# First attention of a two-layer graph network: ScalarE scales five of eight units in place in PSUM, VectorE adds them onto the context one step later

### What is the reference?

```python
q = (x @ Wq.T + bq).reshape(B, N, H, Dh).transpose(0, 2, 1, 3)
k = (x @ Wk.T + bk).reshape(B, N, H, Dh).transpose(0, 2, 1, 3)
v = (x @ Wv.T + bv).reshape(B, N, H, Dh).transpose(0, 2, 1, 3)
kc = k.reshape(B, H, Nc, CHUNK, Dh)          # CHUNK = 256, Nc = 8
vc = v.reshape(B, H, Nc, CHUNK, Dh)
scores = jnp.einsum('bhnd,bhjcd->bhnjc', q, kc) / sqrt(Dh)
scores = jnp.clip(scores, -10.0, 10.0)
scores = jnp.where(mask == 0, -10.0, scores)
attn = jax.nn.softmax(scores, axis=-1)       # over the 256 keys of a chunk
ctx = jnp.einsum('bhnjc,bhjcd->bhnd', attn, vc)   # the eight chunks are added up
```

### What does the change do?

ScalarE now scales units 1, 2, 4, 5 and 7 of each group, in place in `o_ps`. VectorE adds each of them onto the context in one operation that reads PSUM, writes unit 0 in one operation as a product with the broadcast reciprocal, and scales and adds units 3 and 6 in four pieces as before. The end of a unit on VectorE stands one step later (unit u-3 instead of u-2, still behind the mask), the buffers `scaled` and the three adds of a group are gone, and one semaphore `evicted` frees `o_ps` and releases the store.

```diff
@@ -481,7 +481,8 @@
     AHEAD = MASK_AHEAD + S_RING
     ACT_LAG = MASK_AHEAD + EVICT_LAG
     assert BODY_UNITS % P_RING == 0 and NCH % O_RING == 0 and AHEAD < P_RING and PAIR_COUNT > 2
-    assert EVICT_LAG == 2 and O_RING == 4 and NCH % 2 == 0 and NCH // 2 == 4
+    BY_SCALAR = (1, 2, 4, 5, 7)
+    assert EVICT_LAG + 1 < O_RING and 0 not in BY_SCALAR
     with ExitStack() as ctx:
         sb, ps, sem = allocators(nc, ctx, "attend0")
 
@@ -495,7 +496,6 @@
         rest = [sb(f"rest{i}", [P, KT, QG], F16) for i in range(P_RING)]
         inverse = [sb(f"inverse{i}", [P, QT], F32) for i in range(O_RING)]
         context = [sb(f"context{i}", [P, QT, DH], F32) for i in range(2)]
-        scaled = [sb(f"scaled{i}", [P, NCH // 2, QT, DH], F32) for i in range(2)]
         s_ps = [ps(f"s_ps{i}", [P, KT, QG], F32) for i in range(S_RING)]
         o_ps = [ps(f"o_ps{i}", [P, QT, P], F32) for i in range(O_RING)]
 
@@ -507,10 +507,8 @@
         rest_ready = sem("rest_ready")
         probs_free = sem("probs_free")
         inverse_ready = sem("inverse_ready")
-        even_evicted = sem("even_evicted")
-        odd_evicted = sem("odd_evicted")
-        partly_summed = sem("partly_summed")
-        summed = sem("summed")
+        scaled = sem("scaled")
+        evicted = sem("evicted")
         context_stored = [sem(f"context_stored{i}") for i in range(2)]
         sp_held = sem("sp_held")
         block = ctx.enter_context(nc.Block())
@@ -555,7 +553,7 @@
                 sp.dma_start(whole[i][:].rearrange("p t d -> p (t d)"), v_at).then_inc(v_loaded[i], DMA)
 
             def store_group(b, h, g):
-                hold(sp, summed, 2 + NQ * (H * b + h) + g + 1, sp_held)
+                hold(sp, evicted, O_RING + NCH * (NQ * (H * b + h) + g + 1), sp_held)
                 dst = s.ctx[bass.ds(b, 1), g * QG:(g + 1) * QG, h * DH:(h + 1) * DH]
                 sp.dma_start(dst.rearrange("o (t p) d -> p (o t) d", p=P), context[g % 2][:]
                              ).then_inc(context_stored[g % 2], DMA)
@@ -603,7 +601,7 @@
                     pe.wait_ge(probs_ready, BODY_UNITS * it + u + 1)
                 else:
                     pe.wait_ge(rest_ready, rest_count(it, u))
-                pe.wait_ge((even_evicted, odd_evicted)[u % 2], BODY_UNITS // 2 * it + u // 2 + 1)
+                pe.wait_ge(evicted, BODY_UNITS * it + u + 1)
                 upper = probs[u % P_RING][:].bitcast(BF16)
                 for t in range(QT):
                     to = o_ps[u % O_RING][:, t, :]
@@ -641,31 +639,27 @@
                 nc.scalar.activation(probs[u % P_RING][:], probs[u % P_RING][:], ACT.Exp, bias=c.exp_bias[:],
                                      scale=SCALE).then_inc(probs_ready, 1)
 
-            def evict_even(it, u):
-                group, j = u // NCH, u % NCH
+            def scale(it, u):
                 act.wait_ge(inverse_ready, BODY_UNITS * it + u + 1)
-                if j == 0:
-                    act.wait_ge(summed, GROUPS * it + group + 1)
                 for t in range(QT):
-                    last = nc.scalar.activation(scaled[group % 2][:, j // 2, t, :], o_ps[u % O_RING][:, t, 0:DH],
-                                                ACT.Identity, scale=inverse[u % O_RING][:, t:t + 1])
-                last.then_inc(even_evicted, 1)
+                    place = o_ps[u % O_RING][:, t, 0:DH]
+                    last = nc.scalar.activation(place, place, ACT.Identity, scale=inverse[u % O_RING][:, t:t + 1])
+                last.then_inc(scaled, 1)
 
             def step(it, u, first):
                 exponentiate(it, u)
                 at = (it, u - ACT_LAG) if u >= ACT_LAG else (it - 1, u - ACT_LAG + BODY_UNITS)
-                if at[1] % 2 == 0 and (u >= ACT_LAG or not first):
-                    evict_even(*at)
-
-            act.sem_inc(even_evicted, 2)
+                if at[1] % NCH in BY_SCALAR and (u >= ACT_LAG or not first):
+                    scale(*at)
+
             for u in range(BODY_UNITS):
                 step(0, u, first=True)
             with act.Fori(1, PAIR_COUNT) as it:
                 for u in range(BODY_UNITS):
                     step(it, u, first=False)
             for u in range(BODY_UNITS - ACT_LAG, BODY_UNITS):
-                if u % 2 == 0:
-                    evict_even(PAIR_COUNT - 1, u)
+                if u % NCH in BY_SCALAR:
+                    scale(PAIR_COUNT - 1, u)
 
         @block.vector
         def _(dve):
@@ -684,60 +678,53 @@
                 dve.wait_ge(probs_free, P_RING + BODY_UNITS * it + u + 1)
                 nc.vector.reciprocal(inverse[u % O_RING][:], o_ps[u % O_RING][:, :, DH]).then_inc(inverse_ready, 1)
 
-            def evict_odd(it, u):
+            def scaled_count(it, u):
+
+                group, j = u // NCH, u % NCH
+                return len(BY_SCALAR) * (GROUPS * it + group) + sum(other <= j for other in BY_SCALAR)
+
+            def evict(it, u):
+                count = BODY_UNITS * it + u
                 group, j = u // NCH, u % NCH
                 i = group % 2
-                dve.wait_ge(inverse_ready, BODY_UNITS * it + u + 1)
-                if j > 1:
-                    dve.wait_ge(odd_evicted, BODY_UNITS // 2 * it + u // 2 + 2)
+                if j > 0:
+                    dve.wait_ge(evicted, O_RING + count)
                 elif not (isinstance(it, int) and it == 0 and group < 2):
                     dve.wait_ge(context_stored[i], DMA * (NQ * it + group // 2))
+                parts = o_ps[u % O_RING][:, :, 0:DH]
+                if j in BY_SCALAR:
+                    dve.wait_ge(scaled, scaled_count(it, u))
+                    nc.vector.tensor_tensor(context[i][:], parts, context[i][:], ALU.add).then_inc(evicted, 1)
+                    return
+                dve.wait_ge(inverse_ready, count + 1)
+                if j == 0:
+                    nc.vector.tensor_tensor(context[i][:], parts,
+                                            inverse[u % O_RING][:].unsqueeze(2).to_broadcast([P, QT, DH]), ALU.mult
+                                            ).then_inc(evicted, 1)
+                    return
                 for t in range(QT):
-                    part, factor = o_ps[u % O_RING][:, t, 0:DH], inverse[u % O_RING][:, t:t + 1]
-                    if j == 1:
-                        last = nc.vector.tensor_scalar(context[i][:, t, :], part, factor, None, ALU.mult)
-                    else:
-                        last = nc.vector.scalar_tensor_tensor(out=context[i][:, t, :], in0=part, scalar=factor,
-                                                              in1=context[i][:, t, :], op0=ALU.mult, op1=ALU.add)
-                last.then_inc(odd_evicted, 1)
-
-            def add_even(it, group, stage):
-                i = group % 2
-                if stage == 0:
-                    dve.wait_ge(even_evicted, 2 + NCH // 2 * (GROUPS * it + group + 1))
-                    nc.vector.tensor_tensor(scaled[i][:, 0:2], scaled[i][:, 0:2], scaled[i][:, 2:4], ALU.add
-                                            ).then_inc(partly_summed, 1)
-                elif stage == 1:
-                    dve.wait_ge(partly_summed, 2 * (GROUPS * it + group) + 1)
-                    nc.vector.tensor_tensor(scaled[i][:, 0], scaled[i][:, 0], scaled[i][:, 1], ALU.add
-                                            ).then_inc(partly_summed, 1)
-                else:
-                    dve.wait_ge(partly_summed, 2 * (GROUPS * it + group) + 2)
-                    dve.wait_ge(odd_evicted, 2 + NCH // 2 * (GROUPS * it + group + 1))
-                    nc.vector.tensor_tensor(context[i][:], context[i][:], scaled[i][:, 0], ALU.add
-                                            ).then_inc(summed, 1)
-
-            def finish_unit(it, u, first):
-                group, j = u // NCH, u % NCH
-                if u % 2:
-                    evict_odd(it, u)
-                elif j > 0 and group > 0:
-                    add_even(it, group - 1, j // 2 - 1)
-                elif j > 0 and not first:
-                    add_even(it - 1, GROUPS - 1, j // 2 - 1)
+                    last = nc.vector.scalar_tensor_tensor(out=context[i][:, t, :], in0=parts[:, t],
+                                                          scalar=inverse[u % O_RING][:, t:t + 1],
+                                                          in1=context[i][:, t, :], op0=ALU.mult, op1=ALU.add)
+                last.then_inc(evicted, 1)
+
+            def behind(it, u, lag, first):
+
+                if u >= lag:
+                    return it, u - lag
+                return None if first else (it - 1, u - lag + BODY_UNITS)
 
             def step(it, u, first, last):
-                at = (it, u - EVICT_LAG) if u >= EVICT_LAG else (it - 1, u - EVICT_LAG + BODY_UNITS)
-                behind = u >= EVICT_LAG or not first
-                if behind:
-                    invert(*at)
+                to_invert = behind(it, u, EVICT_LAG, first)
```

(17 more changed lines are left out.)

### What does the profiler show before the change?

The page is one execution under the profiler, slowest core; times in us unless marked ns, Lnnn a source line. Parts: engine busy times, 40 slices in busy tenths (PEclk is TensorE's granted clock), DMA queues, the critical chain, the costliest instruction groups (busy, mean ns, idle before and its releaser), DMA issues. The chain is left out here.

```text
span 4174.9 us, 161302 instructions
## 1 busy us (share of the span) xinstructions
PE 3671.8 (88%) x66772; PEld 2780.0 (67%) x66772; DVE 3561.0 (85%) x7034; ACT 3028.9 (73%) x4441; POOL 1989.5 (48%) x1128
## 2 busy tenths in 40 slices
PE   7988799888899888898888998995898988988986
PEld 4555456555555555565555666884898988988886
DVE  5666699999999999999999998783888988988986
ACT  3333478777777777777777785774988888888885
POOL 1111489888898888888888994331000000000000
PEclk9999999999999999999999998998998999999998
DMA  6777412212122122221221214654212122122122
GB/s 212 228 230 228 144 35 62 62 35 61 38 60 62 35 62 47 51 60 39 58 60 38 62 36 153 219 196 144 70 51 91 43 84 91 55 71 91 55 71 63
DMA packets 360116, 370.72 MB, mean 89 GB/s; under 512 B 157552, under 2 KB 324592, under 8 KB 353264
## 3 DMA queue, kind: packets, MB, share of 16 engines
q1 hardware_dynamic: 359408, 360.31, 29.1%
HBM read 222.89 MB, written 137.36 MB: 86 GB/s over the span
## 5 line engine op out<-in xcount | busy, mean ns | idle before, releaser
L763 POOL TENSOR_TENSOR attend_rest<-attend_probs 128x1024 f16<-128x1024 f32 x896 | 1762.5, 1996 | 295.8 <-ACT attend_probs L641 293.0
L641 ACT ACTIVATE attend_probs<-attend_probs,const_exp_bias 128x1024 f32<-128x1024 f32 x1024 | 1180.8, 1153 | 505.4 <-DVE attend_probs L678 505.3
L678 DVE SCALAR_TENSOR_TENSOR attend_probs<-attend_s_ps,layer_clip_mask 128x1024 f32<-128x1024 f32 x1024 | 1220.6, 1192 | 48.1 <-issue 27.0
L1457 PE MATMUL attend_acc<-attend_high,attend_positive 128*128 128x65 bf16 x8192 | 1080.9, 196 | 108.7 <-DVE attend_negative L1542 81.3
L1457 PE MATMUL attend_acc<-attend_low,attend_negative 128*128 128x65 f16 x8192 | 1080.6, 197 | 19.5 <-issue 19.5
L1457 PE MATMUL attend_acc<-attend_high,attend_negative 128*128 128x65 bf16 x8192 | 1080.9, 196 | 14.5 <-issue 14.3
L1457 PE MATMUL attend_acc<-attend_low,attend_positive 128*128 128x65 f16 x8192 | 1081.0, 196 | 4.8 <-issue 4.8
L1489 ACT ACTIVATE attend_sign<-attend_src_row,attend_factors 128x2048 int8<-128x2048 f32 x512 | 987.7, 1989 | 118.6 <-DVE attend_positive L1537 103.4
L619 PEld LDWEIGHTS attend_o_ps<-attend_values,attend_probs 128*128 128x128 bf16 x7168 | 662.7, 98 | 434.4 <-issue 377.0
L1457 PEld LDWEIGHTS attend_acc<-attend_high,attend_positive 128*128 128x128 fp8e4 x8192 | 823.0, 100 | 126.4 <-issue 123.7
L1457 PEld LDWEIGHTS attend_acc<-attend_low,attend_negative 128*128 128x128 fp8e4 x8192 | 815.2, 100 | 16.0 <-issue 15.7
(11 more groups left out here) (135 smaller groups left out, 6316.3 us busy)
## 6 DMA issues: line engine op xcount, KB each, us to landing
attend_src_row<-src_rows SPq DMA_DIRECT2D x32, 1024.0 KB, 5.3
v_ones<-finish_v SPq DMA_DIRECT2D x16, 1072.0 KB, 8.3
attend_value_rows<-v_ones SPq DMA_DIRECT2D x32, 536.0 KB, 3.5
v_split<-project_v_out SPq DMA_DIRECT2D x32, 520.0 KB, 3.0
v_whole<-project_v_sum SPq DMA_DIRECT2D x32, 520.0 KB, 4.8
attend_values<-v_split SPq DMA_DIRECT2D x32, 520.0 KB, 7.0
attend_whole<-v_whole SPq DMA_DIRECT2D x32, 520.0 KB, 8.0
project_x_in<-in_x SPq DMA_DIRECT2D x32, 512.0 KB, 5.9
```

The costliest lines, as they stand in the source:

```text
L641: nc.scalar.activation(probs[u % P_RING][:], probs[u % P_RING][:], ACT.Exp, bias=c.exp_bias[:], scale=SCALE).then_inc(probs_ready, 1)
L678: nc.vector.scalar_tensor_tensor(out=probs[u % P_RING][:], in0=s_ps[u % S_RING][:], scalar=-RAW_CLIP, in1=c.clip_mask[:, KT * j:KT * (j + ...
L763: nc.gpsimd.tensor_tensor(rest[u % P_RING][:], p[:], p[:].bitcast(BF16)[:, :, 1::2], ALU.subtract).then_inc(rest_ready, 1)
L1457: mm = nc.tensor.matmul(to[:, side * DV:(side + 1) * DV], matrices[side][:, j2, cols], part[:, side, j, :], start=first, stop=False, skip_ ...
```

### How long did it take before?

| | |
|---|---|
| median of 3 runs | 4172.07 us (4167.02 to 4176.34) |
| the profiled execution | 4176.68 us, span 4174.9 us |
| TensorE matmul busy | 3671.8 us (88%) |
| VectorE busy | 3561.0 us (85%) |
| ScalarE busy | 3028.9 us (73%) |
| GpSimd busy | 1989.5 us (48%) |
| mean granted TensorE clock | 0.95 |

### Faster or slower?

Faster: a run takes 0.51% less time than it did.

The changed kernel takes 4153.31 us in the median of six runs (4146.57 to 4161.91), against 4174.18 us for the kernel before in six runs on the same chip (4167.02 to 4181.55). The ratio is 0.9949, with a 95% interval of 0.9936 to 0.9962: 21 us, or 0.5%, faster. The profiled execution took 4146.57 us, its span is 4144.7 us, 30 us under the one before.

What follows compares the result with a forecast made beforehand. VectorE bounds the first attention; after the change its loop with ScalarE sums to 14.69 us a group (3.93 + 5.30 + 1.56 + 2.85 + 1.05) against 14.73, gaining 5 us over 128 groups: 4165 us, range 4090 to 4235.

Steps and rivals of the forecast that it cites:

- VectorE's own work falls by 1.5 us a group, to 13.2: First attention: two piecewise evictions and three adds leave VectorE, six PSUM operations come; alone this would give 190 us.
- a loop of mask, exponential, scaling and add: First attention: VectorE waits for ScalarE's scaling, itself behind an exponential needing VectorE's newest mask; nearly the whole gain is lost.
- The loop was put at 14.69 us a group: Steady group of eight units in the first attention: 14.69 us against 14.73 before, leaving 128 x 0.04, 5 us.
- the sum: Loop time per group: mask passes 3.93, exponentials 5.30, scalings 1.56 and 2.85 with handover, adds 1.05; 14.69 us.
- The other terms: Per group in the first attention: three mask passes 3.93 us, three scalings with handover 2.85, three adds from PSUM 1.05.
- The scaling in place in PSUM might be 0.1 us cheaper: ScalarE in the first attention: a scaling 0.1 us cheaper written into PSUM gives 64 us back, about 4105 us.
- ScalarE's stalls, so far absorbed: First attention: ScalarE's stalls, absorbed by the rings before, now stop VectorE; 0.4 us more per group makes 4220 us.
- the way to a slower time: First attention: ScalarE's stalls reach VectorE, 0.4 us more per group, 4220 us; chance of a slower kernel 0.40.

### Why was the prediction right, and where it was off?

The time was forecast as 4165 us, 4090 to 4235, with slightly more chance for faster than for slower; it is 4153.31 us, faster by 0.51%. The main cause of the outcome is that two larger effects nearly cancel in the first attention. VectorE got rid of three adds a group with both inputs in SBUF, which GpSimd's subtractions held up, and the cost of a loop boundary fell from 11.1 to 6.3 us; against this, VectorE now waits in step with ScalarE's scaling, and a steady group of eight units rose from 14.73 to 15.04 us. Over a loop iteration of eight groups that is 4.8 us won and 2.5 us lost. That the time came out within 12 us of the forecast is in part luck: the forecast had the steady group at 14.69 us, 0.35 us too short, which is 45 us over the 128 groups, and it left out the boundary, which gave 14 x 4.8 = 67 us the other way.

**VectorE's own work falls by 1.5 us a group, to 13.2, but a loop of mask, exponential, scaling and add takes the gain back.** Right in the main, and the step that decided the forecast. With ScalarE's scaling put ahead of the exponential, and nothing else changed, the waits for it fell from 133.4 to 1.6 us, the group from 15.04 to 14.11 us, and the kernel from 0.9949 of the time before to 0.967. The gain that was given up is 117 us. The 14.11 us still hold 0.61 us of waiting for TensorE's float32 products, so VectorE without waits comes to 13.5 us, not quite 13.2. When VectorE ended each unit one step earlier, the loop had no room at all: nearly every add waited 2.0 us or more, and the kernel took 5264.56 us.

**The loop was put at 14.69 us a group; it is 15.04.** The term that was too small is the passage from the exponential beside unit 3 to the next one. It was counted as exponential and scaling on ScalarE, 1.06 + 0.78 = 1.84 us, but the trace of the changed kernel shows 2.30 us (1050.19 to 1052.49), with ScalarE idle for 0.37 us at its end:

```profile
1050.19 1.15 ACT L639 ACTIVATE attend_probs<-attend_probs,const_exp_bias 128x1024 f32<-128x1024 f32 x1 [0.63 <-DVE attend_probs L672]
1051.24 0.88 ACT L646 ACTIVATE attend_o_ps<-attend_o_ps,attend_inverse 128x64 f32<-128x64 f32 x4
1052.49 1.15 ACT L639 ACTIVATE attend_probs<-attend_probs,const_exp_bias 128x1024 f32<-128x1024 f32 x1 [0.37 <-DVE attend_probs L672]
```

In that step VectorE is the longer side: reciprocal and mask 1.20, the piecewise eviction of unit 3 0.85 to its own end, and 0.22 of waiting for the float32 products of unit 5, 2.27 in all. A path that alternates between two engines has to be taken step by step at the longer of the two; the sum took ScalarE's side in all. The other terms held, together 0.1 us under the sum: the add from PSUM occupies 0.34 us where 0.35 was estimated.

**The scaling in place in PSUM might be 0.1 us cheaper, which would give 64 us.** It is 0.03 us cheaper for four pieces, 0.88 against 0.91 us. The Trainium skill, page "ScalarE: Activation LUTs", section "Step-by-step: what each stage is for", says that writing to PSUM is quicker for ScalarE than writing to SBUF; the trace agrees in sign, but the size is nearly nothing here, and where the next exponential follows at once it starts 0.78 or 0.79 us behind the start of the scaling in both kernels.

**ScalarE's stalls, so far absorbed, would stop VectorE at 0.4 us a group.** This was the way to a slower time. A steady group did get longer, by 0.31 us, though not by those stalls but by the short term above. The stalls at the boundary did not add to it, and the forecast had no term at all for the loop boundary, where the whole net gain lies. The median lengths of the three adds before were 0.70, 0.79 and 0.53 us, but behind each of 14 boundaries they were 1.3 to 1.8, 1.55 and 1.55 us. Taking one of their inputs from PSUM, in the kernel before and with its other work left in place, brought the boundary from 11.1 to 8.8 us and the kernel to 0.9889 of the time before. That is about half of the 4.8 us that the change saves at a boundary. Of the other half, about 1.7 us an iteration go with a better overlap of stalls: VectorE's idle time by TensorE's two-part units and by its own stalls fell by 24 us in the stage, and a wait of 1.2 to 1.5 us followed by a stall of 2.0 to 2.2 us became one of 2.2 to 2.5 us. Some 0.5 us are the new wait for the scaling, of which only half is left in the group at the boundary, and the small rest is open. The overlap is read from the traces and was not tried by itself, so it stays open what in the new order of VectorE's work brings it. Two things are not the reason. With three adds a group put back, from PSUM, the boundary still cost 6.6 us and this idle time was 88.8 us, so it is not less work on VectorE; and with the scaling ahead of the exponential they were 6.6 and 87.1 us, so it is not ScalarE's order either.

**That GpSimd and VectorE hold each other up is shown by a pair of kernels.** Put into the changed kernel, the same three extra adds a group cost 265 us more with both inputs in SBUF than with one in PSUM: 1555 against 425 ns for two of the three, while the third, which falls where GpSimd is idle, took 409 ns in SBUF too. The Trainium skill, page "SBUF — State Buffer", section "Who interferes with whom", says that a VectorE instruction with two SBUF inputs contends with a GpSimd instruction that reads SBUF, and that the one that starts later is blocked until the other is through. The traces agree: each add of 256 elements with both inputs in SBUF that started during a subtraction of GpSimd, 240 in the kernel before and 255 in the kernel with the extra adds, ended 0.28 us behind that subtraction. In the steady groups of the kernel before the adds started late in a subtraction, and the hold-up was 0.5 us a group (0.79 and 0.53 instead of 0.42 us each), so one steady group doesn't show its full size.

### What carries over to other kernels?

When work moves from a full engine to one with slack, ask in which order the second engine will do it: here the helper's work stood behind an operation that waits for the first engine's last output, which closed a loop and cost 117 us; putting the work that is ready first removes the wait. Compare the same operation's shortest and longest durations before you price it by its mean, and look at the loop boundary apart from the steady groups. A two-input operation of VectorE beside a busy GpSimd was cheaper here with one input in PSUM, 425 against 1555 ns.

### What was not expected of the hardware?

The hold-up hardly shows as a wait: the profile gives the add a longer duration, 1555 instead of 425 ns, and no idle time. It also acts the other way, with GpSimd's subtraction at up to 2408 ns instead of 1894. And whether it bites depends on how the two engines happen to be phased: in the kernel before, with its 384 such adds, 42 were over 1.2 us, all behind loop boundaries, while two thirds of the extra adds, which start 0.05 to 0.8 us into a subtraction, had a mean of 1555 ns.
